# A graph layer's middle stage: the attention's weighted sum as 16 multiply-adds in place of one product and two sums

## What was changed

The product of all four rows and heads (1152 columns) and the two sums over heads (576 and 288 columns) are replaced by 16 instructions of 72 columns, one for each row and head. The first head's four write `pr4` as row times weight; the other twelve multiply and add onto `pr4` in place, each after the instruction four places before it. The semaphore `s_pr` now counts 16 a step instead of 3, and the gather waits for all 16 where it waited for the first of the three.

```diff
-            NATT, NPR, NLG, NROUTE, NPLACE, NAWAY = 7, 3, 3, 11, 4, 9
+            NATT, NPR, NLG, NROUTE, NPLACE, NAWAY = 7, H * J, 3, 11, 4, 9
...
                     if ahead > 1:
-                        pool.wait_ge(s_pr, NPR * s + 1)
+                        pool.wait_ge(s_pr, NPR * (s + 1))
                         pool.wait_ge(idx_in[par], 16 * (h + 1))
                         passed(pool, s_pool_passed)
                         gather(par, idx[:, par, :, :])
...
                     dve.wait_ge(s_att, NATT * s + 7)
-                    nc.vector.tensor_tensor(pr[:, :, :, :],
-                                            gx[:, par, :, 0:H * HW].rearrange("p j (h w) -> p j h w", h=H),
-                                            wide(att2[:, :, :], HW), ALU.mult).then_inc(s_pr, 1)
-                    dve.wait_ge(s_pr, NPR * s + 1)
-                    nc.vector.tensor_tensor(pr2[:, :, :, :], pr[:, :, 0:2, :], pr[:, :, 2:4, :], ALU.add).then_inc(s_pr, 1)
-                    dve.wait_ge(s_pr, NPR * s + 2)
-                    nc.vector.tensor_tensor(pr4[:, :, :], pr2[:, :, 0, :], pr2[:, :, 1, :], ALU.add).then_inc(s_pr, 1)
+                    for h in range(H):
+                        for j in range(J):
+                            part = gx[:, par, j, h * HW:(h + 1) * HW]
+                            if h == 0:
+                                nc.vector.tensor_scalar(pr4[:, j, :], part, att2[:, j, h:h + 1], None, ALU.mult)\
+                                  .then_inc(s_pr, 1)
+                            else:
+                                dve.wait_ge(s_pr, NPR * s + (h - 1) * J + j + 1)
+                                nc.vector.scalar_tensor_tensor(pr4[:, j, :], part, att2[:, j, h:h + 1], pr4[:, j, :],
+                                                               ALU.mult, ALU.add).then_inc(s_pr, 1)
```

## The program it belongs to

```python
# x: 12500 x 256; src, dst: indices of rows; 4 heads of 64 channels
xt = jnp.matmul(x, weight).reshape(-1, heads, out_ch)
row, col = (edge_index[0], edge_index[1])
alpha_l = jnp.einsum('ehd,hd->eh', xt[row], attn_l)
alpha_r = jnp.einsum('ehd,hd->eh', xt[col], attn_r)
alpha = jax.nn.softmax(jax.nn.leaky_relu(alpha_l + alpha_r, 0.01), axis=1)
tmp = jnp.einsum('nh,nhd->nd', alpha[:n], xt[col[:n]])      # the sum that is changed
out = jnp.broadcast_to(tmp[:, None, :], (n, heads, out_ch))
...
xn = _layernorm(x)
x = x + gnn(xn, ...) + mix(xn[None], ...)[0]                # linear attention of 8 heads
x = x + ffn(_layernorm(x)[None], ...)[0]                    # 8 experts, one chosen for each row
```

## Where the time went without the edit

| | |
|---|---|
| median of three runs | 1509.39 us |
| the profiled execution, its own time | 1509.66 us |
| its span | 1507.9 us |
| TensorE busy in the span | 1418.3 us (94%) |
| VectorE busy | 1130.9 us (75%) |
| ScalarE busy | 897.5 us (60%) |
| GpSimd busy | 685.9 us (45%) |
| from 500 to 600 us (middle stage): TensorE busy | 97.38 us |
| VectorE busy | 88.04 us |
| GpSimd busy | 76.16 us |
| granted TensorE clock there | 0.90 |

### Profiler output for the unedited kernel

How to read it: one execution, slowest core, us unless ns; L and a number is a source line. 1 busy time by engine, 2 the same in 40 slices (tenths; PEclk the granted TensorE clock), 3 DMA queues, 4 the chain that set the end, 5 groups by cost and what they waited for, 6 DMA issues and landing times. The chain is left out here.

```text
span 1507.9 us, 30436 instructions
## 1 busy us (share of the span) xinstructions
PE 1418.3 (94%) x9008; PEld 1273.6 (84%) x9008; DVE 1130.9 (75%) x2907; ACT 897.5 (60%) x2017; POOL 685.9 (45%) x604
## 2 busy tenths in 40 slices
PE   5999999998999999998399999999999999999995
PEld 4999999998787788777299999999999999999994
DVE  5888888885588888889457768668686776777764
ACT  2555545553366666666376767667676766757662
POOL 1200111102678777776414454554545644555533
PEclk8999999998699988999599999999999999999998
DMA  4333333332354444456211211313113231212000
GB/s 86 78 86 80 80 88 88 75 88 63 75 126 126 122 123 117 120 125 168 71 57 37 76 21 29 83 43 96 47 39 82 51 92 40 76 40 50 7 16 19
DMA packets 131134, 112.46 MB, mean 75 GB/s; under 512 B 69068, under 2 KB 116877, under 8 KB 130936
## 3 DMA queue, kind: packets, MB, share of 16 engines
q1 hardware_dynamic: 78196, 72.83, 19.3%
q0 software_dynamic: 52864, 38.82, 11.6%
HBM read 76.17 MB, written 43.85 MB: 80 GB/s over the span
## 5 line engine op out<-in xcount | busy, mean ns | idle before, releaser
L1422 POOL DMA_INDIRECT out<-q_all,to_i x128 | 178.9, 1398 | 326.2 <-issue 291.4
L1624 DVE TENSOR_TENSOR h_lo<-q_all,h_hi 128x496 fp32r<-128x496 f32 x256 | 173.3, 677 | 198.3 <-PE psY L1685 82.4
L1500 ACT ACTIVATE h_hi<-psH,b_sb 128x496 fp32r<-128x496 f32 x256 | 172.6, 674 | 229.9 <-PE psH L1708 212.6
L1685 PE MATMUL psY<-w_hi,h_hi 128*124 128x256 f32 x1024 | 289.2, 282 | 0.0
L1685 PE MATMUL psY<-w_hi,h_lo 128*124 128x256 f32 x1024 | 287.1, 280 | 0.0
L1685 PE MATMUL psY<-w_lo,h_hi 128*124 128x256 f32 x1024 | 286.8, 280 | 0.0
L1685 PEld LDWEIGHTS psY<-w_lo,h_hi 128*124 128x124 f32 x1024 | 188.9, 184 | 9.0
L1685 PEld LDWEIGHTS psY<-w_hi,h_hi 128*124 128x124 f32 x1024 | 188.8, 184 | 8.0
L1685 PEld LDWEIGHTS psY<-w_hi,h_lo 128*124 128x124 f32 x1024 | 189.1, 185 | 0.0
L1409 POOL DMA_INDIRECT q_all<-out,from_i x112 | 163.9, 1463 | 54.6 <-issue 54.6
L1502 ACT ACTIVATE q_all<-psH,b_sb 128x496 f32<-128x496 f32 x256 | 170.8, 667 | 0.0
(11 more groups left out here) (241 smaller groups left out, 3303.2 us busy)
## 6 DMA issues: line engine op xcount, KB each, us to landing
x_sb<-in_x SPq DMA_DIRECT2D x50, 448.0 KB
q_all<-in_L_ffn_w SPq DMA_DIRECT2D x16, 1024.0 KB
graph_table<-tab_sb SPq DMA_DIRECT2D x25, 511.0 KB
out<-xd SPq DMA_DIRECT2D x25, 448.0 KB
x_sb<-in_x SPq DMA_DIRECT2D x50, 52.0 KB
out<-q_all,to_i POOLq DMA_INDIRECT x128, 4.2
q_all<-out,from_i POOLq DMA_INDIRECT x112, 4.4
graph_table<-tab_sb SPq DMA_DIRECT2D x25, 59.3 KB
```

The costliest lines, as they stand in the source:

```text
L1422: pool.indirect_dma_start(out=out, in_=o_sb[:, par, j, :], in_offset=None, out_offset=bass.IndirectOffsetOnAxis(ap=to_i[:, par, j:j + 1], ...
L1500: act.activation(h_hi[:, f % 4, :], psH[f % 2][:, 0:TS3], ACT.Relu, bias=b1_sb[:, bass.ds(e * NF + f, 1)]).then_inc(s_hhi_ready, 1)
L1624: nc.vector.tensor_tensor(h_lo[:, f % 4, :], hf[:, f % 4, :], h_hi[:, f % 4, :].bitcast(F32), ALU.subtract).then_inc(s_hlo_ready, 1)
L1685: ins = nc.tensor.matmul(psY[par][j // 2][0:T3, (j % 2) * D:(j % 2 + 1) * D], hh[:, f % 4, j * T3:(j + 1) * T3], w[:, f, :], start=f == 0 ...
```

## On the chip

Slower: a run takes 0.62% more time than it did.

| | before | after |
|---|---|---|
| median, both kernels on the same chip | 1510.21 us | 1520.81 us (1517.86 to 1522.04) |
| ratio | | 1.0062, 95% interval 1.0051 to 1.0074 |
| span of the profiled execution | 1507.9 us | 1518.4 us |
| the weighted sum, mean of the 25 steps | 2.65 us | 3.27 us (3.20 to 3.35) |
| one step of the middle stage, mean of the last 23 | 13.16 us | 13.57 us |

What follows compares the result with a forecast made beforehand. VectorE's and TensorE's chains were taken to end almost together each step. Of 0.4 us less a step on VectorE, at most 0.1 us would reach the end, 1 to 2 us in all: 1508 us, range 1501 to 1518.

Steps and rivals of the forecast that it cites:

- The cost of one instruction: VectorE's weighted sum: 72 columns take 0.23 us, so 16 instructions take 2.2 us, 0.4 us less a step.
- What paces the stage: Middle stage, 25 steps: VectorE's and TensorE's chains end almost together, so at most 0.1 us a step reaches the end.
- That the instructions overlap: VectorE's weighted sum: independent instructions overlap, so the 16 go by at a pitch of about 0.13 us.
- The gathers: GpSimd's gathers wait for the whole sum, about 1 us later; this should cost nothing.
- The other side: VectorE's multiply-adds do not overlap: 0.23 us each, 3.7 us a step, kernel 1531 us; slower by over 0.2%: 0.25.
- half-way case: VectorE's multiply-adds lose half of the rival's pitch loss, and the kernel takes about 1517 us.

## Afterwards

### Why the prediction was wrong

The main cause of the outcome: each of the 16 short instructions reads its attention weight from memory, one per partition, and that read costs 0.06 us of VectorE's time each, about 0.96 us a step. With constants in their place the mean sum fell from 3.27 to 2.27 us and the kernel from 1520.81 us, measured beside 1510.21 us for the kernel before, to 1504.79 us, measured beside 1509.12 us. With the read the new sum is 0.62 us longer than the old one (3.27 against 2.65 us), and 0.41 us of that reached the end of a step, 9.4 us in the last 23 of the 25 steps.

- **The cost of one instruction: the step that failed.** "An instruction costs about 0.16 us plus 1.04 ns a column, so one of 72 columns takes 0.23 us", and four tensor_scalars of 256 columns in 1.38 us gave "a pitch of 0.32 us, which is 0.05 us over the columns". The line was fitted to tensor_tensor, which takes no scalar, and then used to read a tensor_scalar with two scalars from memory. There two things cancelled. Its columns go at about half the time, 0.55 ns each, as two lines with constants show (0.22 us for 128 columns, 0.42 us for 500), and each scalar adds 0.06 us. At 0.55 ns the 256 columns are 0.14 us, and the pitch of 0.32 us is 0.18 us over them, not 0.05 us. The multiply-adds with two tensor inputs showed no such saving in their columns (0.22 us with a constant, where 0.16 us plus 1.04 ns a column gives 0.23 us), only the cost: 0.28 us each, at a pitch of 0.205 us where 0.13 us was forecast. The sum came to 3.27 us in the mean and not 2.2 us. Without the read it was 2.27 us, so the read is nearly the whole of what the forecast sum left out.
- **What paces the stage: a second step that failed, though not the one that turned the sign.** The prediction said that VectorE's chain and TensorE's mix product end almost together in each step, so that of a shorter sum at most 0.1 us a step would be gained. It read this from one step whose product took 5.41 us at a mean granted clock of 0.70. In 12 of the 24 later steps of the kernel before the product took 3.80 us, as in one seen at a granted clock of 1.00, where it ended 1.0 us ahead of the sum. About two thirds passed through both ways: with constants the sum was 0.38 us shorter than the old one and a step 0.25 us, with the change 0.62 us longer and a step 0.41 us. A sum of 2.27 us, near the forecast 2.2 us, thus made the kernel 4.3 us faster and not 1 to 2 us. The rest went into or came out of VectorE's waits for TensorE: its addition stood for the mix product 7.9 us in 260 us with constants, 3.6 us before and 1.4 us with the change.
- **That the instructions overlap.** This held. Their pitch is 0.205 us at a duration of 0.28 us, and it was the same with the chain and its waits taken away (1518.88 us, 2.53 us for the twelve in both).
- **The gathers.** "This should cost nothing" held: with the late wait alone the kernel took 1509.97 us beside 1509.12 us.
- **The other side.** The rival named, that short multiply-adds with scalars from memory go slower, had the right instructions and the wrong reason: not that they fail to overlap, but the read. Its half-way case, "about 1517 us", was the nearest number, and the range ended at 1518 us, below the 1520.81 us measured.

That the length makes the loss was shown from the other side: the old three instructions with a useless fourth of 384 columns (3.24 us a step) took 1517.79 us beside 1509.12 us, 13.54 us a step against 13.57 us with the change. Whether a last 1 to 2 us of the loss has another cause stays open.

The rows that would have given the price stood in the trace of before: 128 columns with two scalars from memory in 0.34 us, and with constants in 0.22 us.

### What to carry to other kernels

Price a short VectorE instruction from a row of the same form: operation, number of tensor inputs, and whether its scalars are constants or read from memory. A pitch taken from another form can hide a cost and a saving that cancel at its size and not at yours. Splitting a broadcast product into many instructions with a scalar each trades columns for fixed costs: here 2016 columns in three instructions became 1152 columns in sixteen, and 864 columns saved at 1.04 ns (0.9 us) were worth less than thirteen more fixed costs (1.5 us). Before calling two engines tied, look at several steps and at the granted clock in each: here TensorE's product took 3.80 us in half of the steps and mostly 5.5 us in the others, and two thirds of any change of VectorE's sum reached the end.

### What the runs showed of the hardware that was not expected

- A scalar read from memory costs VectorE 60 ns in duration (281 against 221 ns, 252 against 192 ns) and as much in pitch (0.205 against 0.144 us).
- In the kernel before, GpSimd's last row gather of one step started at 542.73 us, 0.05 us behind VectorE's product of 1152 columns (542.68 us, 1.36 us long). It took 2.39 us where most take 1.21 us, and ended at 545.12 us, 1.08 us after that product. Beside the 16 short instructions no row gather took over 1.38 us. With constants in them the longest took 1.74 us, and with the old instructions and the fourth sum 2.37 us. The page after has

```profile
L802 POOL DMA_INDIRECT gl<-alpha_l_table,idx x92 | 111.3, 1209 | 71.6 <-issue 37.3
...
L802 POOL DMA_INDIRECT gx<-graph_table,idx x92 | 112.2, 1219 | 28.0 <-issue 28.0
```

where the row gathers' mean was 1336 ns before. The row gathers took 10.7 us less in all. It went into idle time ahead of the alpha gathers, which rose from 48.4 to 71.6 us and also holds the longer steps. VectorE waited for no gather in either kernel, so none of it was won. What holds the gather beside the long product was not tested.
